# A Flamingo-style stack of four layers: how values are projected, how the first queries are laid out, and the order of four queues

## What was changed

In layer 0 the values of a pair came from its keys, through eight matmuls with a constant `fold` for each batch; they are now projected from the context and the weights as in layers 1 and 3 (twelve matmuls for each batch), and the bias of the values is added where the heads leave PSUM (`heads_out`). In the first pair of a layer the queries are projected with each head twice, into both halves of the partitions of banks 2 and 3, so that POOL copies nothing there (`first_queries` and what evacuates it); the scores then wait for VectorE's low part. The values of the second batch go to bank 5, which the queries use, and no longer to bank 6. Within the pair, POOL copies the second head of the next queries after unit 6 instead of 7 and splits the third weight of layer 1 after unit 7 instead of 6; VectorE takes the second `heads_out` later in unit 3; PE makes the first values after the scores of that step and the second keys ahead of the output projection. The call of `keys_hi` moves between two loops' positions on ScalarE.

```diff
-        KV_BANK, Q_BANK = 6, 5
+        V_BANK, KEY_BANK, Q_BANK = (6, 5), 6, 5
...
+        def copied(a, i):
+            return WIDE[a] * (PAIRS - 1) * 4 + (i - 1) * 4
...
 # GpSimd, pair
-                    if more and u in (4, 7):
-                        copy_queries(a, i + 1, u // 7, "s_pn", units(a, i) + u + 1)
-                    if split and u in (1, 3, 6):
+                    if more and u in (4, 6):
+                        copy_queries(a, i + 1, u // 6, units(a, i) + u + 1)
+                    if split and u in (1, 3, 7):
...
-                if a != NARROW:
-                    before = {0: ("s_split", 1), 1: ("s_rs", LNS[2] + 1), 3: ("s_rs2", 1)}[a]
-                    for hh in range(2):
-                        copy_queries(a, 0, hh, *before)
...
 # TensorE
+            def first_queries(a):
+                for hh in range(2):
+                    h, l = (W[:, Q_OFF + hh * HD:Q_OFF + (hh + 1) * HD] for W in (WH, WL))
+                    for k, (lhsT, rhs) in enumerate(((h, xh), (l, xh), (h, xl))):
+                        for half in range(2):
+                            mm = pe.matmul(bank[T_BANK[hh]][half * HD:(half + 1) * HD, :], lhsT, rhs[:], start=k == 0,
+                                           stop=k == 2, skip_group_check=True)
+                    mm.then_inc(s["s_q" if hh else "s_q0"], 1)
...
             def values(a, i, b):
                 for kt in range(KT):
-                    if a == 0:
-                        for hh in range(2):
-                            k = LK[:, bass.ds((i % 2) * (2 * B * SK) + (hh * B * SK + b * SK + kt * P), P)]
-                            mm = pe.matmul(bank[KV_BANK][:, kt * P + hh * HD:kt * P + (hh + 1) * HD], k, fold[:],
-                                           start=True, stop=True)
...
-                    project(bank[KV_BANK][:, kt * P:(kt + 1) * P], [(ch, h), (ch, l), (cl, h)],
+                    project(bank[V_BANK[b]][:, kt * P:(kt + 1) * P], [(ch, h), (ch, l), (cl, h)],
                             s["s_v"] if kt == KT - 1 else None)
...
 # TensorE, scores
-                if u in (0, 2):
-                    pe.wait_ge(s["s_qd"], n * 4 + 2 * hh + 2)
+                if u in (0, 2) and isinstance(i, int) and i == 0:
+                    pe.wait_ge(s["s_lq"], n * 2 + hh + 1)
+                elif u in (0, 2):
+                    pe.wait_ge(s["s_qd"], copied(a, i) + 2 * hh + 2)
...
 # TensorE, pair
                     if u == 1 and more:
-                        pe.wait_ge(*((s["s_kl"], n * 4 + 4) if first else (s["s_lq"], n * 2 + 2)))
+                        pe.wait_ge(*((s["s_kl"], n * 4 + 4) if first else (s["s_ve"], n * B)))
...
-                    if u == 3:
-                        if more:
-                            pe.wait_ge(s["s_kl"], n * 4 + 6)
-                        else:
-                            pe.wait_ge(s["s_ve"], n * B)
-                        values(a, i, 0)
                     if u + AHEAD < UNITS:
                         scores(a, i, u + AHEAD)
...
                     if u == 0 and more:
-                        if not first:
-                            pe.wait_ge(s["s_ve"], n * B)
+                        pe.wait_ge(s["s_kl"], n * 4 + 4)
                         keys(a, nxt, 0)
                     if u == 2 and not first:
                         for half in range(2):
                             attend(a, i - 1, 1, half)
+                    if u == 3:
+                        pe.wait_ge(s["s_kl"], n * 4 + (6 if more else 4))
+                        values(a, i, 0)
+                    if u == 4 and more:
+                        pe.wait_ge(s["s_ve"], n * B + 1)
+                        keys(a, nxt, 1)
                     if u == 4 and not first:
                         for b in range(B):
                             out_project(a, i - 1, b)
-                    if u == 4 and more:
-                        pe.wait_ge(s["s_ve"], n * B + 1)
-                        keys(a, nxt, 1)
...
                     if u == 7:
                         if more:
-                            pe.wait_ge(s["s_kl"], n * 4 + 8)
+                            pe.wait_ge(s["s_lq"], n * 2 + 4)
                         else:
-                            pe.wait_ge(s["s_ve"], n * B + 1)
+                            pe.wait_ge(s["s_ve"], n * B)
                         values(a, i, 1)
...
 # ScalarE
+            def first_queries_hi(a):
+                for hh in range(2):
+                    act.wait_ge(s["s_q" if hh else "s_q0"], WIDE[a] * (PAIRS if hh else 1) + 1)
...
+                    act.activation(TQ[:, hh * NTOK:(hh + 1) * NTOK], bank[T_BANK[hh]][:], ACT.Identity,
                                    **kw).then_inc(s["s_tq"], 1)
...
+                    if u == 2 and more:
+                        keys_hi(a, nxt, 0)
                     if u + AHEAD - 1 < UNITS:
                         exponentials(a, i, u + AHEAD - 1)
...
-                    if u == 1 and more:
-                        keys_hi(a, nxt, 0)
...
 # VectorE
+            def first_queries_lo(a):
+                for hh in range(2):
+                    dve.wait_ge(s["s_tq"], WIDE[a] * PAIRS * 2 + hh + 1)
...
+                    dve.scalar_tensor_tensor(out=LQ[:, at], in0=bank[T_BANK[hh]][:], scalar=scalar, in1=TQ[:, at], op0=op,
+                                             op1=ALU.subtract).then_inc(s["s_lq"], 1)
...
-                ins = dve.tensor_copy(dst, src)
+                if BIASED[a]:
+                    ins = dve.tensor_scalar(dst, src, kb[a][:, bass.ds(i, 1)], None, ALU.add)
+                else:
+                    ins = dve.tensor_copy(dst, src)
...
-                    if u in (0, 3) and not first:
-                        heads_out(a, i - 1, u // 3)
+                    if u == 0 and not first:
+                        heads_out(a, i - 1, 0)
+                    if u == 3 and more:
+                        queries_lo(a, nxt, 0)
                     if u % 2:
                         probs_out(a, i, u)
...
+                    if u == 3 and not first:
+                        heads_out(a, i - 1, 1)
+                    if u == 4 and more:
+                        queries_lo(a, nxt, 1)
-                    if u in (2, 4) and more:
-                        queries_lo(a, nxt, u // 4)
```

More of the change, by code:

```diff
@@ L70, in flamingo_layers @@
         S_BANK, T_BANK, PV_BANK, Y_BANK = (0, 1), (2, 3), 4, 7
-        KV_BANK, Q_BANK = 6, 5
+        V_BANK, KEY_BANK, Q_BANK = (6, 5), 6, 5
         def key_bank(i, b):
-            return bank[Q_BANK if isinstance(i, int) and i == 0 and b == 1 else KV_BANK]
-        def query_bank(i):
-            return bank[T_BANK[0] if isinstance(i, int) and i == 0 else Q_BANK]
+            return bank[Q_BANK if isinstance(i, int) and i == 0 and b == 1 else KEY_BANK]
         x = sb("x", [P, NT, C])
@@ L107, in flamingo_layers @@
         brow = [sb(f"brow{a}", [1, C]) for a in range(LAYERS)]
-        qb = {a: sb(f"qb{a}", [P, PAIRS if a == 0 else 1]) for a in (0, NARROW)}
+        qb = {a: sb(f"qb{a}", [P, PAIRS + 2 if a == 0 else 1]) for a in (0, NARROW)}
         kb = {a: sb(f"kb{a}", [P, PAIRS if a == 0 else 1]) for a in (0, NARROW)}
-        fold = sb("fold", [P, HD], F16)
         kone = sb("kone", [P, 1])
@@ L221, in PT_of @@
             return PT[b][:, hh] if hh < 2 else more_PT[b][:, hh - 2]
-        FIRST = [(kb[0][:], "kb0"), (qb[0][:], "qb0"), (fold[:], "fold"), (wx[:], "wx"), (brow[0][:], "brow0")]
+        FIRST = [(kb[0][:], "kb0"), (qb[0][:], "qb0"), (wx[:], "wx"), (brow[0][:], "brow0")]
         MISC = [(iota1[:], "iota1"), (gates[:], "gates"), (lng[:], "lng"), (lnb[:], "lnb"), (ln3[:], "ln3"),
@@ L236, in flamingo_layers @@
         names = """s_const s_hi0 s_ctxh s_ctxl s_split s_split0 s_tg s_x s_mv s_rs s_mv2 s_rs2 s_xn s_xn2 s_xt s_xc s_xh s_xl
-            s_k s_kh s_kl s_q s_tq s_lq s_qd s_v s_ve s_S s_max s_exp s_rc s_pn s_T s_tea s_ted s_PV s_ot s_op s_yb
+            s_k s_kh s_kl s_q s_tq s_q0 s_lq s_qd s_v s_ve s_S s_max s_exp s_rc s_pn s_T s_tea s_ted s_PV s_ot s_op s_yb
             s_lgt s_lgs s_ex s_pr s_prT s_slot s_slT s_oh s_og s_ga s_xgh s_xgl s_xg s_ogt s_ogc s_up s_h s_dn s_ys s_cb
@@ L416, in split_first, with copy_queries @@
                 pool.tensor_tensor(lo, src, hi, ALU.subtract).then_inc(s["s_split"], 1)
-            def copy_queries(a, i, hh, s_before, n_before):
+            def copy_queries(a, i, hh, n_normalised):
                 r, o = slice(hh * HD, (hh + 1) * HD), slice((1 - hh) * HD, (2 - hh) * HD)
@@ L422, in copy_queries @@
                 pool.wait_ge(s["s_lq"], (WIDE[a] * PAIRS + i) * 2 + hh + 1)
-                pool.wait_ge(s[s_before], n_before)
+                pool.wait_ge(s["s_pn"], n_normalised)
                 for Q in (TQ, LQ):
                     pool.tensor_copy(Q[o, at], Q[r, at]).then_inc(s["s_qd"], 1)
-                pool.wait_ge(s["s_qd"], (WIDE[a] * PAIRS + i) * 4 + 2 * hh + 2)
+                pool.wait_ge(s["s_qd"], copied(a, i) + 2 * hh + 2)
```

(52 more changed lines are left out.)

## What the kernel has to compute

```python
x = x + tanh(g_xattn[a]) * xattn_a(layernorm(x), ctx_1024)
x = x + tanh(g_ffn[a]) * ffn_a(layernorm(x))

# layer 0
q = (query @ Wq + bq).reshape(B, Sq, 16, 64)
v = (value @ Wv + bv).reshape(B, S, 16, 64)
align = softmax(einsum('bqhd,bkhd->bhqk', q, v) / sqrt(64))
context = einsum('bhqk,bkhd->bqhd', align, v)
out = concat([context.reshape(B, Sq, 1024), query], 2) @ Wfc + bfc
# layers 1 and 3
q = x @ Wq;  k, v = split(ctx @ Wkv)
out = softmax(q @ k.T * 64**-0.5) @ v @ Wo + bo
```

## Where the time went without the edit

| what | value |
|---|---|
| median of three runs | 705.76 us |
| the profiled execution, its own time | 707.39 us |
| the profiled execution, span of the trace | 705.6 us |
| PE matmul busy | 642.4 us (91%) |
| DVE busy | 486.2 us (69%) |
| ACT busy | 413.1 us (59%) |
| POOL busy | 279.4 us (40%) |
| mean granted TensorE clock | 0.977 |
| chain that ended last, by engine | PE 66%, DVE 14%, POOL 7%, issue 6%, ACT 3% |

### One profiled run, no edit

How to read it: one execution, slowest core, us unless ns; L and a number is a source line. 1 busy time by engine, 2 the same in 40 slices (tenths; PEclk the granted TensorE clock), 3 DMA queues, 4 the chain that set the end, 5 groups by cost and what they waited for, 6 DMA issues and landing times.

```text
span 705.6 us, 14735 instructions
## 1 busy us (share of the span) xinstructions
PE 642.4 (91%) x4585; PEld 394.0 (56%) x4585; DVE 486.2 (69%) x1172; ACT 413.1 (59%) x867; POOL 279.4 (40%) x463
## 2 busy tenths in 40 slices
PE   6899999988897899999889988988896999999997
PEld 2566666654593566666644833344553666666545
DVE  4688888846826888888465567862465888888433
ACT  4777777740225877777437137863426777677261
POOL 3455555651003455445247311210513545445151
PEclk9799999999998999999999999999998999999999
DMA  5570000000006000000000200000000000000000
GB/s 153 221 318 0 0 0 0 0 1 1 0 14 258 1 1 0 0 0 0 2 1 0 90 1 1 2 1 2 1 1 0 1 1 0 0 0 0 1 0 16
DMA packets 8205, 19.21 MB, mean 27 GB/s; under 512 B 2661, under 2 KB 4969, under 8 KB 7529
## 3 DMA queue, kind: packets, MB, share of 16 engines
q1 hardware_dynamic: 8168, 18.72, 7.2%
HBM read 18.46 MB, written 0.26 MB: 27 GB/s over the span
## 4 chain that ended last, share of the span: by engine, by line
PE 66%; DVE 14%; POOL 7%; issue 6%; ACT 3%; POOLq 1%; SPq 1%; DMA 1%; DVEq 0%
PE bank L513 10%; PE bank L568 10%; PE bank L588 7%; PE bank L559 5%; PE bank L560 5%; PE bank L997 4%; POOL prob L385 3%; PE bank L1002 3%; PE bank L596 3%; PE bank L1042 3%; PE bank L715 2%; POOL LQ L425 2%; DVE nmax L1367 2%; PE bank L1012 2%; PE bank L500 2%
## 5 line engine op out<-in xcount | busy, mean ns | idle before, releaser
L385 POOL TENSOR_SCALAR prob<-prob,prec 128x512 f32<-128x512 f32 x192 | 133.5, 696 | 173.8 <-DVE prec L1372 162.5
L1117 ACT ACTIVATE prob<-bank,nmax 128x512 f32<-128x512 f32 x192 | 132.1, 688 | 50.6 <-DVE nmax L1367 30.9
L568 PE MATMUL bank<-ident,prob 128*128 128x128 f32 x768 | 121.8, 282 | 9.6 <-POOL prob L385 7.5
L568 PEld LDWEIGHTS bank<-ident,prob 128*128 128x128 f32 x768 | 90.3, 143 | 57.6 <-issue 23.7
L1367 DVE TENSOR_REDUCE nmax<-bank 128x1 f32<-128x512 f32 x128 | 87.5, 684 | 26.8 <-PE bank L560 24.9
L588 PE MATMUL bank<-PT,V 128*64 128x256 f32 x768 | 94.1, 386 | 2.8 <-ACT V L1105 1.8
L559 PE MATMUL bank<-LK,TQ 128*128 (+1 forms) x192 | 75.6, 394 | 17.8 <-POOL LQ L425 15.2
L1377 DVE COPY PT<-bank 128x512 f32<-128x512 f32 x96 | 66.0, 688 | 26.6 <-PE bank L568 25.5
L500 PE MATMUL bank<-ones 128*128 128x512 f16 x284 | 74.7, 391 | 3.2 <-POOL g L344 1.5
L560 PE MATMUL bank<-LK,LQ 128*128 (+1 forms) x192 | 75.5, 393 | 0.0
L588 PEld LDWEIGHTS bank<-PT,V 128*64 128x64 f32 x768 | 50.9, 136 | 42.0 <-issue 21.4
(11 more groups left out here) (289 smaller groups left out, 1152.6 us busy)
## 6 DMA issues: line engine op xcount, KB each, us to landing
w<-in_w SPq DMA_DIRECT2D x2, 2048.0 KB, 13.2
wst<-in_wv SPq DMA_DIRECT2D x3, 512.0 KB, 5.5
wst<-in_wq SPq DMA_DIRECT2D x3, 512.0 KB, 3.5
wo<-in_wo SPq DMA_DIRECT2D x2, 512.0 KB, 9.9
wst<-in_wk SPq DMA_DIRECT2D x2, 512.0 KB, 4.4
wg<-in_wg SPq DMA_DIRECT2D x1, 1024.0 KB, 18.1
wu<-in_wu SPq DMA_DIRECT2D x1, 1024.0 KB, 20.1
wd<-in_wd SPq DMA_DIRECT2D x1, 1024.0 KB, 22.0
```

What stands on the lines that cost most here:

```text
L385: pool.tensor_scalar(prob[:, u % 4, :], prob[:, u % 4, :], prec[:, u:u + 1], 1.0, ALU.mult, ALU.mult).then_inc(s["s_pn"], 1)
L568: mm = pe.transpose(bank[T_BANK[u % 2]][:, kt * P:(kt + 1) * P], prob[:, u % 4, kt * P:(kt + 1) * P], ident[:])
L1117: act.activation(prob[:, u % 4, :], bank[S_BANK[u % 2]][:], ACT.Exp, bias=nmax[:, u:u + 1], scale=SCALES[a] if BIASED[a] else 1.0, accum_o ...
```

## Forecast, written ahead of the run

The prediction took TensorE to bound the wide attentions. Gains of 4 us (values), 7.7 and 6.5 us (copies) and 3.6 us (starts) sum to 21.8 us; less 5 us of new waits leaves 17 us: 689 us, range 680 to 700.

## Measured

Change in run time: -3.1%.

The kernel after takes 684.86 us, the median of four runs (681.51 to 685.26), against 706.66 us before; the ratio is 0.9686 with a 95% interval of 0.9653 to 0.9719, so the change takes off about 22 us. The traced execution of after took 681.51 us, the lowest of the four, so its stages sum to about 4 us more gain than the medians.

A forecast was written before the change was run, and what follows sets the result against it.

The forecast's parts named there:

- What bounds the pairs: Steady pairs of the wide attentions: only TensorE's own work and its gaps count; it is busy 16.24 of 16.99 us in layer 0.
- The values of layer 0: Layer 0's pairs: projecting the values instead of folding matmuls saves about 0.5 us a pair, 4 us over eight pairs.
- The copies after unit 6: POOL's earlier copy saves 0.55 us for fourteen pairs of layers 1 and 3, 0.93 us for seven of layer 0.
- New waits of 5 us: Wide pairs: fuller VectorE and values after the scores bring back about 0.2 us a pair, 5 us in all.
- The starts: First pairs of three layers: part of the 2.90 us wait for copies goes, 1.2 us a layer, 3.6 us in all.
- The forecast's way to a loss: Later values delay second keys, heads and output projection 1 us in each of 21 pairs, ending near 709 us; slower 0.05.

## Looking back

### Why the prediction was right, and which steps of it missed

**The main cause.** The change took off 22 us (ratio 0.9686, 0.9653 to 0.9719) because TensorE waits less inside the wide attentions. In the traces about 16 us come from the eighteen steady pairs, whose length fell from 17.0 to 15.54 us in layer 0 and from 15.87 to 15.27 us in layers 1 and 3, and about 10 us from the starts of the three layers; the traced run of after was 3.4 us quicker than the median, which is why these sum to more than 22. Forecast were 689 us with 680 to 700; measured were 684.86.

**What bounds the pairs.** The forecast said that only TensorE's work and gaps count there. For layers 1 and 3 the trace after bears this out, as far as modelled ends can: 15.27 us busy in a pair of 15.27 us of layer 1, with no other engine in the chain. In layer 0 it is not the whole account, though the profile shows TensorE busy for all of 15.54 us. Three of the eight groups of transposes in a pair start 0.13 to 0.14 us after POOL has normalised what they read, and the steps that end with these three are together 0.24 us longer than in layer 1, nearly all of the 0.27 us between the two pairs. With the folding matmuls put back, the profile names POOL at one of these places and the pair keeps its 15.54 us. With VectorE's old order put back, POOL ended 0.10 us later behind the second values; the pair of layer 0 grew by 0.16 us and that of layer 1 not at all. So VectorE and POOL hold layer 0's pair as well.

**The values of layer 0: right way, wrong reading, and not a term of its own.** The forecast took 0.5 us a pair, from the folding matmuls' share of the chain. With projection alone on the kernel before, a pair fell from 17.0 to 16.01 us, twice that. From start to start the two folding sets of the kernel before took 1.13 and 1.33 us, the second with a wait of 0.38 us behind it; the projecting sets took 0.76 and 0.69 us in their place. The forecast gave that wait to POOL's copies, as "issue" did not say whose it was. But POOL had ended the normalisation 0.77 us before the wait ended; the wait was gone with projection alone, the copies unmoved; and it was there (0.39 us) in the kernel before with nothing but the orders inside the pair changed. So it goes with the folding matmuls in the shared bank. In the kernel after they cost nothing: put back, they took 0.76 and 0.77 us a set where the projecting ones took 0.76 and 0.80, both up to where POOL was done.

**The copies after unit 6.** Forecast: 0.55 us a pair in layers 1 and 3, 0.93 in layer 0. The row of 0.55 us was the idle time of the weight loads; from start to start, the transposes ahead of the scores take 0.49 us after the change and 0.97 before. With the copies alone put back behind unit 7 the pair was longer by 0.40 us in layer 1, 0.55 in layer 3 and 0.32 in layer 0. The mechanism held, since POOL's copy stood ahead of the scores in the chain again; the size for layer 0 was three times too large. Its 0.38 us was the wait that goes with the folding matmuls, and of the 0.43 us by which the scores came later, 0.12 came back at the second values, where TensorE otherwise waits for POOL.

**New waits of 5 us: this step failed.** The forecast let 0.2 us a pair come back, because VectorE would be full and the values now follow the scores. In layer 0 about as much came back, the 0.24 us behind VectorE and POOL, under 2 us in all; in the pair of layer 1 TensorE loses hardly anything so. The order on TensorE that was feared was a gain: with the old one put back alone it cost 0.30 us a pair in layer 0 and 0.22 in layer 1. In layer 1 the parts roughly add up: 0.40 for the copies' place, 0.22 for TensorE's order, 0.04 for the second bank of the values, against a fall of 0.60. In layer 0 they don't: on the kernel before, the new orders of POOL, TensorE and VectorE alone take off 1.04 us, the projection alone 1.0, all together 1.46. The forecast's way to a loss, 1 us of waits in each of 21 pairs and 709 us, was also added up wrongly: 21 us off its gain of 21.8 would end near 705 us, and 709 needs the 5 us of new waits on top.

**The starts: the largest miss.** The forecast had 1.2 us for each of three layers, 3.6 in all; the traces show 1.63, 3.79 and 4.51 us. The time from the first queries to the first scores itself fell by 1.2 us in layer 0 and 1.8 us in layers 1 and 3 (4.15 to 2.35). Left out was what the standing did to the clock: before, with TensorE idle for 2.90 us ahead of the scores, the granted clock of the first pair behind it was 0.88 and 0.87, after it was 1.00. With the copied first pairs put back, clock and time fell back together (0.86, 24.81 and 24.62 us for that stretch, against 22.61); with the same copies and the wait filled by twelve matmuls that do no work for the result, the clock was 1.00 and the stretch took 22.67 and 22.79 us. That is about 2 us for each of layers 1 and 3, given back by an engine that doesn't stand. All eight starts of layers 1 and 3 with the wait of 2.90 us, in four traced kernels, show 0.86 to 0.88; of the fourteen without it or with it filled, thirteen show 1.00 and one 0.93, so the wait is not the only thing that can lower the clock there. The Trainium skill, "TensorE: Matmul & The Clock Gate", section "Part 1: The HAM clock gate", says the array runs at 1.2 GHz when it has been idle and at 2.4 GHz when busy; the trace agrees, with matmuls of 512 columns 0.22 us apart before the wait and up to 0.43 us apart behind it.

**The sum.** The terms added to 21.8 us, the measured fall, but by chance: the starts were 6 us too small, and the terms of layer 0 were counted as separate where they overlap. Taking 5 us off for new waits put the forecast 4 us too high.

**What stays open.** Why the first set of folding matmuls took 1.13 us in the old order, and what TensorE waits for in the 0.38 us behind the second, was not tried by itself. The trace shows a register instruction ahead of their weight loads in the six looped pairs; but these stand there too with the folding matmuls put into the kernel after, where the sets took 0.76 and 0.77 us, so they are not enough to explain it. Why layer 0's end got longer with the projected values is open too.

### What to carry to other kernels

Price a wait of the engine that bounds the kernel twice: the wait itself, and the slower clock of what comes after it if the engine is TensorE; the granted clock in the windows behind the wait tells the second part, and filling matmuls buy it back. Terms read off one chain are prices of leaving that chain, not of removing the work: two changes that each free 1 us of the same pair freed 1.46 together, so test them alone and together before adding them up. A busy share of 100% doesn't show that an engine never waits: here starts that kept 0.13 us from POOL's ends showed a wait that the modelled ends of the matmuls hid. And a copy that another engine makes for TensorE belongs where TensorE still has other work, here one unit earlier.

### What the runs showed of the hardware

Matmuls that fill only 64 of the 128 columns ran two at a time when their outputs lay in different halves of the partitions: the twelve of the doubled first queries, 512 columns each, started in twos, 2 to 4 ns apart, and had all started within 1.1 us (206.65 to 207.76). Six such steps of 0.215 us, the step of one full-width matmul, make 1.3 us. So projecting each head twice cost TensorE about 0.65 us more than the three full-width matmuls of before, not the 1.9 us of nine more matmuls one after another. The Trainium skill, "TensorE: Matmul & The Clock Gate", section "The mechanism" under the packing of small matmuls, says that matmuls at different positions of the array run concurrently; this trace agrees.

Matmul weights whose address depends on the loop's register came with an extra instruction in the weight-load queue, 32 to 51 ns each in the trace of before:

```profile
L536 PEldq FUSED_REGOPS  x78: 42/46/51, 46.5 to 141.4; - x78
L536 PEldq ALU_OP  x18: 32/32/32, 46.6 to 140.7; - x18
```

These are 96, as many as the weight loads of the folding matmuls in the six pairs that run in the loop (96 of 128). The projected values load the context, whose address is fixed, and only 31 of their 576 loads in the trace of after stand behind one.
